# Near terms of two Chebyshev layers from fp32r parts, and the negative side of the ELU on ScalarE

### What is the reference?

```python
def cheb_conv(x, L, W, b):
    Tx0 = x
    out = Tx0 @ W[0]
    Tx1 = L @ x
    out = out + Tx1 @ W[1]
    Tx2 = 2.0 * (L @ Tx1) - Tx0
    out = out + Tx2 @ W[2]
    return out + b

h = elu(cheb_conv(x, L, W0, b0))
h = elu(cheb_conv(h, L, W1, b1))
x = layernorm(x + h)
```

### What was edited?

The near terms' four operands (two weight matrices per layer, two 128x512 data tiles per tile) are split in a high and a low part in fp32r. ScalarE copies the high parts of a tile's data at chunks 6 and 7, VectorE subtracts for the low parts at chunks 6 and 7, and six fp32r matmuls before chunk 10 take the place of two fp32 ones before chunk 8. The weights' parts are made once: high parts on ScalarE in the cosine stage, low parts on VectorE in pass 2. VectorE's min(z + b, 0) becomes ScalarE's relu(-z - b), and the exp reads it with scale -1.

```diff
+        near_hi = [at(f"near_hi{i}", 72 + 2 * i, TW, F32R) for i in range(2)]
+        near_lo = [at(f"near_lo{i}", 76 + 2 * i, TW, F32R) for i in range(2)]
+        near_w_hi, near_w_lo = at("near_w_hi", 149, LAYERS * 2 * P, F32R), at("near_w_lo", 151, LAYERS * 2 * P, F32R)
...
+        def near_weight(i):
+            b, k = i // 2, i % 2
+            return cheb_s[:, (b * 3 + 1) * P:(b * 3 + 2) * P] if k else cheb_mix[:, 2 * b * P:(2 * b + 1) * P]
+        def near_part(parts, i):
+            return parts[:, i * P:(i + 1) * P]
+        def near_plane(i, t):
+            return (a_cols if i else plane_y)[:, tile(t)]
...                                              # ScalarE
+                if j == 3:
+                    act.wait_ge(weights_mixed, 1)
+                    for i in range(2 * LAYERS):
+                        copy(near_part(near_w_hi, i), near_weight(i)).then_inc(near_w_hi_kept, 1)
...
-                act.activation(relu_stage[:, :], ps[:, tile(tau)], ACT.Relu, bias=chebb_s[:, b:b + 1]).then_inc(pos_kept, 1)
+                act.activation(relu_stage[:, :], ps[:, tile(tau)], ACT.Relu, bias=chebb_s[:, b:b + 1])
+                act.activation(exp_stage[:, :], ps[:, tile(tau)], ACT.Relu, bias=cheb_minus[:, b:b + 1],
+                               scale=-1.0).then_inc(neg_kept, 1)
+            def near_hi_of(b, t, i):
+                act.wait_ge(a_cols_kept, CREDIT + TILES * (b + 1))
+                copy(near_hi[i][:, :], near_plane(i, t)).then_inc(near_hi_kept, 1)
...
-                act.activation(exp_stage[:, :], exp_stage[:, :], ACT.Exp).then_inc(exp_kept, 1)
+                act.activation(exp_stage[:, :], exp_stage[:, :], ACT.Exp, scale=-1.0).then_inc(exp_kept, 1)
...
+                if n_pass % 2 == 0 and c in (6, 7):
+                    near_hi_of((n_pass - 1) // 2, t, c - 6)
...                                              # TensorE
+                pe.wait_ge(near_lo_kept, 2 * (TILES * b) + 2 + 2 * t)
                 dst = ps[:, tile(t)]
-                pe.matmul(dst, cheb_mix[:, 2 * b * P:(2 * b + 1) * P], plane_y[:, tile(t)], start=False, stop=False)
-                pe.matmul(dst, cheb_s[:, (b * 3 + 1) * P:(b * 3 + 2) * P], a_cols[:, tile(t)], start=False, stop=False)
+                for i in range(2):
+                    w_hi, w_lo = near_part(near_w_hi, 2 * b + i), near_part(near_w_lo, 2 * b + i)
+                    pe.matmul(dst, w_hi, near_hi[i][:, :], start=False, stop=False)
+                    pe.matmul(dst, w_hi, near_lo[i][:, :], start=False, stop=False)
+                    pe.matmul(dst, w_lo, near_hi[i][:, :], start=False, stop=False)
...
-                if n_pass % 2 == 0 and c == 8:
+                if n_pass % 2 == 0 and c == 10:
                     near_terms((n_pass - 1) // 2, t)
...                                              # VectorE
+            dve.tensor_scalar(cheb_minus[:, :], chebb_s[:, :], -1.0, None, ALU.mult)
...
-            def neg_of(b, tau):
-                dve.wait_ge(pos_kept, TILES * b + tau + 1)
-                dve.tensor_scalar(exp_stage[:, :], ps[:, tile(tau)], chebb_s[:, b:b + 1], 0.0, ALU.add, ALU.min).then_inc(
-                    neg_kept, 1)
+            def near_lo_of(b, t, i):
+                dve.wait_ge(near_hi_kept, 2 * (TILES * b) + i + 1 + 2 * t)
+                sub(near_lo[i][:, :], near_plane(i, t), near_hi[i][:, :]).then_inc(near_lo_kept, 1)
...
-                if what == "h" and c == 3:
-                    neg_of(b, tau)
+                if n_pass == 2 and c == 5 and isinstance(t, int):
+                    dve.wait_ge(near_w_hi_kept, 2 * LAYERS)
+                    for i in range(2 * LAYERS):
+                        sub(near_part(near_w_lo, i), near_weight(i), near_part(near_w_hi, i)).then_inc(near_w_lo_kept, 1)
+                if n_pass % 2 == 0 and c in (6, 7):
+                    near_lo_of((n_pass - 1) // 2, t, c - 6)
```

More of the change, by code:

```diff
@@ L99, in gnn_kernel @@
         chebb_s = sb("chebb_s", LAYERS)
+        cheb_minus = sb("cheb_minus", LAYERS)
         ident = sb("ident", P)
@@ L162, in gnn_kernel @@
         lo_cheb = [at(f"lo_cheb{i}", (52 if i < 2 else 97) + 4 * i, CW, F32R) for i in range(SPLITS)]
-        assert base + 149 * KB <= nc.sbuf_usable_end
+        near_hi = [at(f"near_hi{i}", 72 + 2 * i, TW, F32R) for i in range(2)]
+        near_lo = [at(f"near_lo{i}", 76 + 2 * i, TW, F32R) for i in range(2)]
+        near_w_hi, near_w_lo = at("near_w_hi", 149, LAYERS * 2 * P, F32R), at("near_w_lo", 151, LAYERS * 2 * P, F32R)
+        assert base + 153 * KB <= nc.sbuf_usable_end
         y_dram = nc.dram_tensor("y_scratch", [N, P], F32)
@@ L202, in gnn_kernel @@
         a_hi_kept, a_lo_kept = sem("a_hi_kept"), sem("a_lo_kept")
-        weights_mixed, pos_kept, neg_kept, exp_kept = (
-            sem("weights_mixed"), sem("pos_kept"), sem("neg_kept"), sem("exp_kept"))
+        near_w_hi_kept, near_w_lo_kept, near_hi_kept, near_lo_kept = (
+            sem("near_w_hi_kept"), sem("near_w_lo_kept"), sem("near_hi_kept"), sem("near_lo_kept"))
+        weights_mixed, neg_kept, exp_kept = (
+            sem("weights_mixed"), sem("neg_kept"), sem("exp_kept"))
         h_staged, h_turned, h_hi_kept, h_lo_kept = sem("h_staged"), sem("h_turned"), sem("h_hi_kept"), sem("h_lo_kept")
@@ L1145, in near_terms @@
                 if isinstance(t, int):
-                    pe.wait_ge(a_cols_kept, CREDIT + TILES * (b + 1))
+                    pe.wait_ge(near_w_lo_kept, 2 * LAYERS)
+                pe.wait_ge(near_lo_kept, 2 * (TILES * b) + 2 + 2 * t)
                 dst = ps[:, tile(t)]
-                pe.matmul(dst, cheb_mix[:, 2 * b * P:(2 * b + 1) * P], plane_y[:, tile(t)], start=False, stop=False)
-                pe.matmul(dst, cheb_s[:, (b * 3 + 1) * P:(b * 3 + 2) * P], a_cols[:, tile(t)], start=False, stop=False)
+                for i in range(2):
[3 more added lines that the diff above has]
+                    pe.matmul(dst, w_lo, near_hi[i][:, :], start=False, stop=False)
             def turn_h(b, tau):
@@ L1624, in _ @@
                         chunk_steps(n_pass, t, c, "ah"[half], b, t - 1)
-            neg_of(LAYERS - 1, TILES - 1)
             h_of(LAYERS - 1, TILES - 1)
```

### Where does the old version spend its time?

The page is one execution under the profiler, slowest core; times in us unless marked ns, Lnnn a source line. Parts: engine busy times, 40 slices in busy tenths (PEclk is TensorE's granted clock), DMA queues, the critical chain, the costliest instruction groups (busy, mean ns, idle before and its releaser), DMA issues.

```text
span 1276.0 us, 17632 instructions
## 1 busy us (share of the span) xinstructions
PE 1241.6 (97%) x6038; PEld 783.8 (61%) x6038; DVE 698.1 (55%) x805; ACT 822.3 (64%) x945; POOL 169.5 (13%) x191
## 2 busy tenths in 40 slices
PE   9999999999999999999999699999999999999995
PEld 8677744544444445444445455664887788887774
DVE  4877600010101001101114999998888989888996
ACT  4676665555555646555556877784877777877773
POOL 0201000000000000000001444576200000000332
PEclk9999999999999999999999799999999999999998
DMA  6988500000000100000002455557788899999992
GB/s 236 342 287 284 174 1 1 1 1 1 1 1 1 50 1 9 9 1 9 9 9 89 149 157 161 169 158 243 263 280 315 301 321 336 337 324 319 311 312 110
DMA packets 66167, 193.93 MB, mean 152 GB/s; under 512 B 7424, under 2 KB 11264, under 8 KB 65984
## 3 DMA queue, kind: packets, MB, share of 16 engines
q1 hardware_dynamic: 62112, 184.51, 42.1%
q0 software_dynamic: 2704, 6.03, 1.6%
q10 hardware_dynamic: 1296, 2.62, 0.6%
HBM read 189.99 MB, written 3.15 MB: 151 GB/s over the span
## 4 chain that ended last, share of the span: by engine, by line
PE 87%; DVE 7%; DMA 2%; issue 2%; POOL 1%; ACT 1%; DVEq 0%; POOLq 0%; SPq 0%; ACTq 0%
PE ps L954 20%; PE ps L947 17%; PE ps L803 9%; PE ps L805 9%; PE ps L804 9%; PE ps L816 5%; PE ps L1088 2%; PE ps L1090 2%; PE ps L1089 2%; DVE top_i L1477 2%; DVE top_v L1473 2%; PE ps L834 1%; DVE lo_cheb L1206 1%; DMA raw_front<-in_adj_t 1%; PE ps L963 1%
## 5 line engine op out<-in xcount | busy, mean ns | idle before, releaser
L617 ACT ACTIVATE probs<-ps 128x1024 f32<-128x1024 f32 x288 | 271.5, 1031 | 149.8 <-PE ps L947 149.8
L1206 DVE TENSOR_TENSOR lo_cheb<-raw_cheb,hi_cheb 128x1024 fp32r<-128x1024 f32 x216 | 261.8, 1237 | 30.9 <-ACT hi_cheb L509 26.0
L509 ACT ACTIVATE hi_cheb<-raw_cheb 128x1024 fp32r<-128x1024 f32 x216 | 226.9, 1058 | 74.2 <-PE ps L805 59.6
L954 PE MATMUL ps<-probs,v_rows 128*64 128x512 f32 x1152 | 262.9, 598 | 0.0
L954 PEld LDWEIGHTS ps<-probs,v_rows 128*64 128x64 f32 x1152 | 76.3, 136 | 149.3 <-issue 124.3
L947 PE MATMUL ps<-q_hi,k_hi 64*128 64x512 f32 x576 | 122.7, 421 | 0.0
L803 PE MATMUL ps<-hi_cheb,a_hi 128*128 128x512 f32 x288 | 118.5, 412 | 0.5 <-DVE lo_cheb L1206 0.4
L947 PE MATMUL ps<-q_hi,k_lo 64*128 64x512 f32 x576 | 113.9, 389 | 0.0
L947 PE MATMUL ps<-q_lo,k_hi 64*128 64x512 f32 x576 | 113.6, 389 | 0.0
L805 PE MATMUL ps<-hi_cheb,a_lo 128*128 128x512 f32 x288 | 112.5, 391 | 0.0
L804 PE MATMUL ps<-lo_cheb,a_hi 128*128 128x512 f32 x288 | 112.3, 390 | 0.0
(11 more groups left out here) (175 smaller groups left out, 1822.5 us busy)
## 6 DMA issues: line engine op xcount, KB each, us to landing
raw_cheb<-in_adj_t SPq DMA_DIRECT2D x264, 512.0 KB, 5.0
raw_front<-in_adj_t SPq DMA_DIRECT2D x72, 512.0 KB, 5.0
adj_kept<-in_adj_t SPq DMA_DIRECT2D x6, 512.0 KB, 10.8
x_rows_s<-in_x_rows SPq DMA_DIRECT2D x6, 256.0 KB, 4.0
plane_x<-in_x_cols SPq DMA_DIRECT2D x6, 256.0 KB, 5.5
plane_x<-in_x_rows ACTq DMA_DIRECT2D x1, 1536.0 KB, 6.6
y_scratch<-y_rows SPq DMA_DIRECT2D x6, 256.0 KB, 2.4
out_rows<-out_stage POOLq DMA_DIRECT2D x5, 256.0 KB, 4.5
```

The lines of the kernel that those rows point to most:

```text
L509: return act.activation(dst, src, ACT.Copy)
L617: act.activation(probs[g % PROBS], ps[:, HEADS * s * TW:HEADS * (s + 1) * TW], ACT.Tanh).then_inc(tanh_done, 1)
L954: mm = pe.matmul(bank(6)[h * DH:(h + 1) * DH, :], v_rows[b][:, g * P + h * DH:g * P + (h + 1) * DH], probs[g % PROBS][:, h * TW:(h + 1) * TW],
L1206: return dve.tensor_tensor(out=dst, in0=a, in1=b.bitcast(F32), op=ALU.subtract)
```

### How fast was the old version?

| what | value |
|---|---|
| time, median of 3 | 1278.34 us |
| profiled execution, own time / span | 1277.67 us / 1276.0 us |
| granted TensorE clock, mean | 0.991 |
| busy: PE / ACT / DVE | 1241.6 / 822.3 / 698.1 us |
| 996 to 1014 us (pass 2): PE / DVE / ACT busy of 18 us, DMA share | 18.00 / 15.77 / 13.31, 0.88 |
| 1050 to 1130 us (pass 3): PE / DVE / ACT busy of 80 us, DMA share | 80.00 / 71.71 / 62.80, 0.93 |
| 1185 to 1225 us (pass 4): PE / DVE / ACT busy of 40 us, DMA share | 39.80 / 39.22 / 29.19, 0.91 |

### What was predicted before the run?

The prediction took TensorE to bound pass 2 and VectorE pass 4. About 0 for pass 2, +2 us for pass 4's last four tiles and perhaps -0.5 for its first two were summed to about +1.7 us: 1280 us, range 1274 to 1285.

### Faster or slower?

About level: a run takes 0.42% more time than it did.

The changed kernel takes 1283.13 us (median of 6 runs, 1281.96 to 1283.57); the kernel before takes 1278.66 us beside it (one of its six runs was a slow one, 1406.01 us, and is left out of the ratio). The ratio is 1.0042 (95% interval 1.0032 to 1.0052): slower by 0.42%, about 5 us. The profiled execution has a span of 1281.9 us against 1276.0.

A forecast was written before the change was run, and what follows sets the result against it.

The forecast's parts named there:

- no change: Whole kernel: the time stays the same, given chance 0.40, against 0.27 for faster and 0.33 for slower.
- named terms, 0, +2 and -0.5: Pass 2 nets about 0 us, pass 4's last four tiles add 2 us, its first two may give back 0.5 us.
- TensorE's saving: Near terms in passes 2 and 4: six fp32r matmuls take 1.36 us against 1.72, saving 0.36 us a tile on TensorE.
- crediting VectorE with the min: VectorE, each tile: loses the min (0.74 us), gains two subtractions of about 0.62 us each, about 0.5 us more.
- net 0 forecast: Pass 2: TensorE's saving and its wait for a late low part net about 0, between -2 and +2 us.
- one late low part: Pass 2, chunk 8: the low part comes late and TensorE waits some 0.2 to 0.6 us.
- the forecast's balance: Pass 2: the 0.36 us saved per tile is about cancelled by a 0.2 to 0.6 us wait at chunk 8.
- +2 forecast less 0.5: Pass 4: VectorE's 0.5 us more lengthens each of the last four tiles, +2 us; the first two may return 0.5 us.
- which was to gain: Pass 4, first two tiles, 18.56 us between their near terms: they may give back 0.5 us.

### Why was the prediction right in its range and wrong in its likeliest case?

**The main cause.** The kernel is 0.42% slower because the two 128x512 subtractions that make the near terms' low parts (0.60 us each) were put on VectorE. In pass 4 VectorE had no time left (39.2 us busy of 40); in pass 2 it had (15.8 of 18), but there they stand between the chunks' own low parts, and those of chunks 8 and 9 come about 0.2 us too late for TensorE. With them made only in the first tile of passes 2 and 4, and all else of the change kept, the kernel took 0.9992 of the time before in place of 1.0042. The matching copies of ScalarE cost nothing: made once a pass, they left it at 1.0048.

**Range and likeliest case.** The forecast was 1280 us, within 1274 to 1285, with "no change" the likeliest; 1283.13 us came out. The kind of mechanism was named: the low part of chunk 8 late in pass 2, VectorE the bound in pass 4. The sum was too small, +1.7 us (its named terms, 0, +2 and -0.5, give +1.5) against about +5: pass 2 was short by 1.5 us and pass 4 by 2.5 us. That the time still lies in the range is owed to the range's width.

**TensorE's saving, right.** Six fp32r matmuls were put at 1.36 us against 1.72 for the fp32 ones; they took 1.38. Where the two subtractions were made once a pass, a pass-2 tile fell from 18.56 to 18.16 us.

**The step that failed first: crediting VectorE with the min.** The forecast took the two subtractions (+1.2 us) less the min (0.66 to 0.74 us) as a net load of about 0.5 us per tile, and put ScalarE's added work in gaps. The min's removal relieved nothing. The min had stood where VectorE, without it, waits for ScalarE's high part of chunk 4, and its replacement, a second relu of 0.57 us on ScalarE, goes ahead of that very high part. VectorE now stands idle there, 0.87 us in pass 2 and 0.51 us in pass 4. So VectorE's round of a pass-4 tile took on 1.20 - 0.66 + 0.51 = 1.05 us, not 0.5; since VectorE had pauses of 0.2 to 0.6 us in each of these tiles before, the tiles grew by 0.75 us on average (19.14 to 19.89). The move alone, in the kernel before, measured a ratio of 1.0000 (0.9991 to 1.0009). With the min put back on VectorE and the near terms left in parts, the kernel took 1.0038, and the pass-4 tile stayed at 19.85 us against 19.89.

**Pass 2, net 0 forecast, +1.5 us measured.** The forecast named one late low part, that of chunk 8, and a wait of 0.2 to 0.6 us for it. Two came late, by 0.23 us at chunk 8 and 0.22 us at chunk 9, and after each gap TensorE's next start came 0.35 us later instead of 0.23, so the two gaps cost about 0.7 us. With the 0.36 us saved a tile is 0.37 us longer, over five tiles 1.85 us, less 0.4 us that the first tile saves. One of the two gaps came with the moved min: with the min put back on VectorE only chunk 9 was late, by 0.22 us, and the tile was 18.59 us against 18.56 before, so that the saving and the wait about cancel, which is the forecast's balance, though at chunk 9 and not at chunk 8. With the min moved, VectorE's sum for the transpose starts 0.91 us ahead of that transpose (975.30 to 976.21) in place of 1.23 us (974.02 to 975.25): 0.32 us later, and the tile is 0.34 us longer.

**Pass 4, +2 forecast less 0.5, +4.0 measured.** The forecast let only the last four tiles pay and thought that the first two might gain. From near term to near term the last four grew from 19.15 to 19.89 us, 0.74 us each in place of 0.5, and the tile ahead of them, which was to gain, grew from 18.56 to 19.87 us. From transpose to transpose, every tile but the first became one of VectorE's round: 18.66, 19.26, 19.12 and 19.51 us before became 19.88, 19.89, 19.87 and 19.90, together +2.99, and the stretch from there to the last transpose went from 16.28 to 17.33. That VectorE's round is the tile shows in the kernel with the min back: 19.94 us from min to min with no pause, and tiles of 19.93 us behind the first. Less the two subtractions that round is about 18.74 us, an estimate for the kernel before; 0.5 us more already makes it longer than the 18.56 us of the tile that was to gain.

**What was not forecast to matter and did not, or little.** The near terms' place: moved from chunk 8 to 10 in the kernel before, still in fp32, they cost 0.15% (0.05 to 0.24%).

**What the move was for.** The Trainium skill, "Perfetto Trace Analysis", section "Optimizing Scalar/DVE Operations", says that moving work to ScalarE may make sense where VectorE is saturated. Here VectorE was, at 39.2 busy of 40 us in pass 4, and the move of the min gained nothing by itself (ratio 1.0000), because the work went ahead of what VectorE was waiting for.

Open: no kernel was run with the second relu behind the high part of chunk 4, where it might relieve VectorE, and none with the two subtractions at another place of the tile, where pass 2, with time left on VectorE, might not pay for them.

### What carries over to other kernels?

When an instruction moves from a full engine to one that feeds it, look at what the full engine waits for just there: if the new instruction goes in front of that, the freed time comes back as a wait, and it should not be credited. When a faster form of a matmul needs its operands prepared, price the preparation on the engine that is the bound of that stage: here 0.36 us on TensorE were bought with 1.2 us on VectorE. Where an engine's round from one marker to the same marker of the next tile has no pause, its length is the tile, and the neighbours' gains are worth nothing.

### What did the runs show of the hardware?

An fp32 128x512 matmul appears as two records 0.43 us apart, 0.86 us in all, and an fp32r one takes 0.227 us: three fp32r ones for one fp32 save only 0.18 us (0.86 less 0.68) at a granted clock of 1.00. A wait of TensorE costs more than its length: behind a gap the first matmul is followed after 0.34 to 0.35 us, in place of 0.23.

In pass 4 the low part made from adj_kept and the one behind it take 2.06 us each, against 1.22 us in pass 2, in the kernel before and after alike. That is 1.7 us of VectorE in a tile, more than the two near_lo. They run while GpSimd forms the output rows; the two low parts ahead of them, which run while GpSimd forms inv_std, take 2.36 us together:

```profile
1201.38 2.36 DVE L1238 TENSOR_TENSOR lo_cheb<-raw_cheb,hi_cheb 128x1024 fp32r<-128x1024 f32 x2
1203.66 2.06 DVE L1238 TENSOR_TENSOR lo_cheb<-adj_kept,hi_cheb 128x1024 fp32r<-128x1024 f32 x1
1205.64 2.06 DVE L1238 TENSOR_TENSOR lo_cheb<-raw_cheb,hi_cheb 128x1024 fp32r<-128x1024 f32 x1
```

```profile
1201.53 1.97 POOL L416 TENSOR_TENSOR inv_std<-var_eps,half_power 128x4 f32<-128x4 f32 x1 [13.37 <-DVE var_eps L1497]
1203.49 1.15 POOL L510 TENSOR_TENSOR out_stage<-sum_stage,mean_var 128x512 f32<-128x512 f32 x1
1204.72 1.90 POOL L513 TENSOR_TENSOR out_stage<-out_stage,inv_std 128x512 f32<-128x512 f32 x1
```

The Trainium skill, "SBUF — State Buffer", section "Who interferes with whom", says that a VectorE instruction with two inputs in SBUF contends with a GpSimd instruction that reads SBUF. The trace agrees for the output rows, 0.84 us longer each, and shows no delay beside inv_std, which works on 128x4. No kernel was run without GpSimd's work there, so the cause is argued from the overlap alone.
